# Moving a softmax reciprocal behind the next mask, and two rotary-table builds on GpSimd to later steps

## The diff under test

In the last stage the reciprocal of a tile is taken one step later, directly behind the next tile's mask and ahead of whatever else VectorE does in that step. In the first stage the second half of the keys' tables is made at step 7 instead of 6, and the queries' tables at step 14 instead of 10. No arithmetic changes.

```diff
-    KEY_GAINS, QUERY_GAINS = (1, 6), 10
+    KEY_GAINS, QUERY_GAINS = (1, 7), 14
...
             for s in range(FIRST, END):
                 if 0 <= s < S_:
                     masked(s)
+                if 1 <= s <= S_:
+                    reciprocal(s - 1)
                 if s in round_at:
                     rope(round_at[s])
...
                 if expert_at(TAKE_AT, s) is not None:
                     take(expert_at(TAKE_AT, s))
-                if 0 <= s < S_:
-                    reciprocal(s)
```

## The computation

```python
    x = x + s * g                      # after layer 0: attention a (normed heads) and attention b, experts
    xn = _layernorm(x, axis=-1)
    s = _L1_attn_ref(xn, ...)          # 16 heads, 4 key heads, window 64 and 32 front keys
    g = _silu(_L1_ffn_ref(xn, ...))    # 8 experts, top 2
    x = x + s * g

# in layer 0, attention a: layernorm per head with gain and bias, then the rotary embedding
        k = _layernorm(k, kn_g, kn_b)
        k = k * cos + _rotate_half(k) * sin
# in layer 1
        scores = scores + mask[None, None, :, :]
        attn = jax.nn.softmax(scores, axis=-1)
        out = jnp.einsum('bhqk,bhkd->bhqd', attn, v)
```

## Where the time went without the edit

| | |
|---|---|
| time, median of 3 runs | 531.61 us (531.51 to 532.15) |
| profiled execution, its time | 533.27 us |
| profiled execution, span of the slowest core (core 0) | 531.3 us |
| spans of all cores | 525.9 to 531.3 us |
| TensorE busy over the span | 498.1 us (94%) |
| VectorE / ScalarE / GpSimd busy | 396.6 / 336.5 / 256.4 us |
| core 0, 490 to 516 us: TensorE / VectorE / ScalarE busy of 26.00 | 24.75 / 13.72 / 12.72 us |
| core 0, 516 to 531.3 us: TensorE / VectorE / ScalarE busy of 15.30 | 9.73 / 4.63 / 6.68 us |

### One profiled run, no edit

The page is one execution under the profiler, slowest core; times in us unless marked ns, Lnnn a source line. Parts: engine busy times, 40 slices in busy tenths (PEclk is TensorE's granted clock), DMA queues, the critical chain, the costliest instruction groups (busy, mean ns, idle before and its releaser), DMA issues.

```text
span 531.3 us, 10393 instructions; the slowest of 8 cores (525.9 to 531.3 us)
## 1 busy us (share of the span) xinstructions
PE 498.1 (94%) x3500; PEld 446.5 (84%) x3500; DVE 396.6 (75%) x1001; ACT 336.5 (63%) x816; POOL 256.4 (48%) x278
## 2 busy tenths in 40 slices
PE   2888989999999999999999999999999998989995
PEld 2677879989899899798889899999999997577774
DVE  4797788566797796978987537778998897575452
ACT  2777776584786985877865546657666662235453
POOL 1208493052284564746461004666678763324351
PEclk9999999999999999999999999888899999899999
DMA  5642100300301503000013015988768730000000
GB/s 163 179 143 91 39 2 2 100 1 0 101 2 44 176 1 101 2 1 0 2 41 126 33 41 168 314 263 262 225 233 249 244 108 1 1 0 2 1 1 18
DMA packets 24599, 46.23 MB, mean 87 GB/s; under 512 B 3666, under 2 KB 17388, under 8 KB 24548
## 3 DMA queue, kind: packets, MB, share of 16 engines
q1 hardware_dynamic: 24548, 45.58, 27.7%
HBM read 45.35 MB, written 0.22 MB: 86 GB/s over the span
## 4 chain that ended last, share of the span: by engine, by line
PE 75%; DVE 11%; ACT 5%; issue 4%; POOL 2%; DVEq 2%; DMA 1%; ACTq 0%; POOLq 0%
PE g_banks L65 8%; PE g_banks L67 8%; PE g_banks L66 8%; PE l_psO L65 4%; PE l_psP L654 4%; PE l_psO L67 4%; PE l_psO L66 4%; PE e_psY L65 3%; PE l_psJ L65 3%; PE l_psJ L67 2%; PE l_psJ L66 2%; PE e_psY L66 2%; PE e_psY L67 2%; PE l_psJ L1446 2%; PE l_psJ L695 2%
## 5 line engine op out<-in xcount | busy, mean ns | idle before, releaser
L2155 POOL TENSOR_TENSOR e_gl<-e_gf,e_gh 128x212 fp32r<-128x212 f32 x56 | 47.9, 858 | 61.5 <-ACT e_gh L1985 61.2
L851 ACT ACTIVATE l_pr<-l_pr,l_nm 120x964 f32<-120x964 f32 (+4 forms) x56 | 56.1, 1001 | 20.4 <-DVE l_nm L1037 20.4
L1037 DVE CUSTOM_DVE_ANT_0 l_pr<-g_banks,g_mask 120x964 f32<-120x964 f32 (+3 forms) x48 | 55.3, 1152 | 12.0 <-PE g_banks L67 11.8
L65 PE MATMUL l_psO<-l_pth,l_vh 128*128 128x240 f32 (+1 forms) x192 | 56.7, 295 | 1.0 <-DVE l_ptl L1043 0.9
L859 ACT ACTIVATE l_pth<-l_psP 128x480 fp32r<-128x480 f32 (+2 forms) x78 | 39.6, 540 | 27.2 <-PE l_psP L654 27.1
L67 PE MATMUL g_banks<-e_xth,e_ulo 128*128 128x212 f32 x200 | 56.5, 283 | 0.0
L66 PE MATMUL g_banks<-e_xtl,e_uhi 128*128 128x212 f32 x200 | 56.5, 282 | 0.0
L65 PE MATMUL g_banks<-e_xth,e_uhi 128*128 128x212 f32 x200 | 56.2, 281 | 0.0
L66 PE MATMUL l_psO<-l_ptl,l_vh 128*128 128x240 f32 (+1 forms) x192 | 53.1, 277 | 0.0
L67 PE MATMUL l_psO<-l_pth,l_vl 128*128 128x240 f32 (+1 forms) x192 | 53.1, 276 | 0.0
L1979 ACT ACTIVATE e_th<-g_banks 128x212 f32<-128x212 f32 x56 | 19.4, 348 | 46.4 <-PE g_banks L67 42.4
(11 more groups left out here) (316 smaller groups left out, 1621.7 us busy)
## 6 DMA issues: line engine op xcount, KB each, us to landing
g_w_raw<-in_w_experts SPq DMA_DIRECT2D x28, 768.0 KB, 6.0
c_w_raw<-in_w_experts SPq DMA_DIRECT2D x8, 384.0 KB, 6.7
c_raw<-in_w_qkv_c SPq DMA_DIRECT2D x8, 328.0 KB, 6.2
l_wraw<-in_w_qkv_b SPq DMA_DIRECT2D x4, 512.0 KB, 4.4
l_woraw<-in_w_o_b SPq DMA_DIRECT2D x4, 512.0 KB, 5.1
l_wraw<-in_w_qkv_a SPq DMA_DIRECT2D x4, 512.0 KB, 6.7
l_woraw<-in_w_o_a SPq DMA_DIRECT2D x4, 512.0 KB, 4.7
c_lr<-in_lora SPq DMA_DIRECT2D x12, 112.0 KB, 5.6
```

Source lines behind the costliest of these rows:

```text
L65: pe.matmul(out, wh, xh, start=start, stop=False)
L851: act.activation(x, x, ACT.Exp, scale=-1.0, bias=nm[0:r, c:c + 1], accum_out=rs[0:r, s:s + 1]).then_inc(probs, 1)
L1037: dve.tensor_tensor_reduce(out=pr[0:r, s % NPR, 0:n], in0=psS[0:r, 0:n], in1=m, scale=-1.0, scalar=BIG, op0=ALU.add, op1=ALU.min, accum_ou ...
L2155: pool.tensor_tensor(gl[:, n % G4, :], gf[:, n % G4, :], gh[:, n % G4, :].bitcast(F32), ALU.subtract).then_inc(g_lo, 1)
```

## Expected

TensorE was taken to bound the last stage (busy 24.75 of 26.00 us). Rotary rounds, 472 to 475 us and the end gave about 0.9 us, the first stage zero: 531.6 less 0.9 gives 530.7 us, 8 in 10 between 529.6 and 532.0.

## On the chip

New time over old: 0.9978, so close to no change.

The changed kernel takes 529.76 us (median of 12 runs) against 531.43 us for the kernel before (12 runs beside them). The medians are 1.67 us apart; the ratio, taken over the fast runs alone (one run of the changed kernel, 544.40 us, was slow), is 0.9978 with a 95% interval of 0.9968 to 0.9989, which is 1.2 us less, between 0.6 and 1.7 us. The profiled execution took 528.95 us; its slowest core spans 527.1 us.

A forecast was written before the change was run, and what follows sets the result against it.

The forecast's parts named there:

- faster by over 0.2%: Whole kernel: the forecast's case of a time lower by more than 0.2%, chance 0.43.
- within 0.2%: Whole kernel: the forecast's case of a time changed by no more than 0.2%, chance 0.42.
- In the first stage the effect is zero: First stage, moved tables: nothing waits for the tables before group 4, so their move was put at zero.
- The queries' block at step 14 costs nothing: First stage: the 7.0 us block delays the weights' low part some 3.6 us, but TensorE wants it only around 132 us.
- Most of VectorE's 9.6 us of waiting covers time in which the next scores are not there: Last stage: VectorE waits 9.6 us for the exponential in 13 places, mostly while the next scores are not there yet.
- About 0.5 us near the end: End of last stage: masks running ahead remove about 0.5 us of waiting before two reciprocals and the last queries' copy.
- 0.1 us for each of three rotary rounds and 0.1 to 0.2 us around 472 to 475 us: Last stage: 0.1 us gained per rotary round, another 0.1 to 0.2 us where the mask holds up scores two steps later.

## Afterwards

### Why the prediction was right in its range and wrong in its terms

The forecast was 530.7 us, 0.9 us less, from the last stage alone; measured were 529.76 us against 531.43, a ratio of 0.9978 (0.9968 to 0.9989), 1.2 us less. The direction and the rough size held, but the sum was put together from the wrong terms, and that it came near is partly luck: it had about 0.3 us too much in the last stage and nothing of the first stage's 0.4 to 0.5 us. The interval lies on both sides of a change of 0.2%, so the measurement does not decide between "faster by over 0.2%" and "within 0.2%".

**The main cause.** The gain has two parts, each of which stands alone. Taking each softmax reciprocal behind the next mask instead of ahead of it gives 0.63 us in the last stage (52.40 to 51.77 us from the first mask to the output projection, with that part made alone). Making the second half of the keys' tables one step later gives 0.42 to 0.47 us in the first stage (267.14 to 266.72 us with the tables alone moved, 266.67 in the changed kernel, medians of the cores). Together that is about 1.1 us.

**"In the first stage the effect is zero": this step failed.** It looked for a reader of the tables and for work queued behind them on GpSimd, and found none that TensorE waits for. That was right, but not the whole of what GpSimd does to the others. While GpSimd works on operands in SBUF (the on-chip memory of both engines), a VectorE operation that reads two inputs from SBUF can be held up. Before, VectorE's rotary products of step 6, the step in which the second half of the keys' tables was made, took 1.40 and 1.07 us beside the tables; with the tables a step later both take 0.69 us. VectorE is behind there, so the mask that follows comes 0.87 us earlier and TensorE's wait of 0.97 us for it vanishes; later VectorE's low parts of the weights meet the moved tables (2.07 us against 1.62) and 0.44 us is lost again. With 7.5 us of fills put into GpSimd's queue in the same place the two products stayed at 0.69 us, although the rotary addition was held back by 1.5 us (31.75 us behind the first mask; 30.24 in the changed kernel, 31.81 in the kernel before); with products of SBUF operands in place of the fills they took 1.51 and 1.63 us and the stage became 269.4 us. The queue's order is thus ruled out. The clue stood in the trace of the kernel before: the same operation took 0.69 us with GpSimd idle and 1.40 us with it busy.

The Trainium skill states this on "SBUF — State Buffer", section "SBUF: two separate sides": a VectorE operation with two SBUF inputs and a GpSimd operation that reads SBUF take turns on one pair of ports, and the one that starts second is blocked for the whole of the other. The runs agree in the main. The product that started at 67.85 us met a table operation that ended at 68.70; 0.85 us of waiting and 0.69 of work would be 1.54 us, and it took 1.40. The fills, which read nothing, slowed nothing, and VectorE's subtraction with one operand in PSUM, the matmul results' memory (L1043), takes 1.21 us for two pieces with GpSimd busy and 1.20 with it idle. On who loses, the order of the starts is no sure guide when they are close (last section).

**"The queries' block at step 14 costs nothing": held.** The weights' low part behind it came 2.34 us later, counted from the first mask, and TensorE did not wait for it. The prediction had put that delay at 3.6 us, since it took the block's 7.03 us from step 10, where two of its operations were themselves held up (1.01 and 0.79 us instead of 0.46 each); at step 14 it took 6.15 us. One rotary product was slow beside the weights' low part (1.27 us at 119.70 us), and step 17's mask was 0.48 us later than its neighbours; at step 19 that had been absorbed. With the keys' half moved and the queries' tables left at step 10 the stage took the same 266.7 us.

**"Most of VectorE's 9.6 us of waiting covers time in which the next scores are not there": held.** VectorE's wait ahead of the reciprocals fell to 2.4 us, 7.2 us less, its wait ahead of the masks for TensorE's scores grew from 3.1 to 9.9 us, and the stage gained 0.63 us.

**"About 0.5 us near the end": held.** Deferring only the last six reciprocals gave 0.42 us. There masks and exponentials took turns while ScalarE still had the copy of the last queries ahead of it; with the full change that copy came 0.64 us earlier, counted from the stage's first mask.

**"0.1 us for each of three rotary rounds and 0.1 to 0.2 us around 472 to 475 us": too large, and the second term that missed.** Up to the mask of tile 22 the stage gained 0.20 us (43.05 to 42.85 us behind the first mask), not 0.4 to 0.5.

The profiled spans, 531.3 and 527.1 us, must not be taken for the effect: 3.3 us of the difference lie between the two attention stages, where the change touches nothing, at granted clocks of 0.94 and 0.97.

### What to carry to other kernels

Work on GpSimd that nobody waits for is not free: see which VectorE operations with two SBUF inputs run beside it, and compare each one's duration there with the same operation's elsewhere in the trace. Put long GpSimd operations beside VectorE work that reads PSUM. In a pipeline of mask, exponential and reciprocal, take the reciprocal behind the next mask if nobody needs it sooner, but size the gain by the few steps in which the next scores are ready and waiting, not by the idle time in front of it.

### What the runs showed of the hardware

- A product of two SBUF operands on VectorE (128x512, f32) takes 0.69 us alone and up to 1.63 us beside a steady row of GpSimd products of 1.29 us; the weights' low part in two pieces of 128x256 takes 0.88 us alone and 2.73 us beside them.
- The loss goes either way. With the queries' tables at step 10 behind the moved keys' half, GpSimd lost: two short operations took 1.10 us instead of 0.60, and VectorE kept its 0.68 us. In the kernel before, the weights' low parts ahead of step 9's mask (two operations, 1.41 us alone) and a table operation of 0.46 us start almost together. On six cores GpSimd starts 0.06 to 0.08 us behind, takes 1.0 us, and VectorE 1.62; on the other two it starts 0.05 to 0.06 us behind, keeps its 0.46 us, and VectorE takes 1.94. Those two are the cores whose first stage is 0.3 us longer (267.4 us); with the reciprocals alone moved they are four of eight, and GpSimd starts 0.06 us behind on cores of both kinds.
- 13 GpSimd fills of 128x512 took 7.54 us and left VectorE alone.
- The end of the program has two levels, and TensorE's clock makes them. From the projection's start to the end it is 8.0 us on 38 of the 64 cores traced, and 8.6 to 9.1 us on the other 26, with 0.45 us more ahead of the projection. Each of the 26, and none of the 38, has a stretch at a granted clock of 0.50 (1.2 of 2.4 GHz) that begins 1.3 to 2.2 us ahead of the projection. Core 5 of the kernel before, that stretch and then from the projection to the end:

```profile
515.17:518.58 3.41, 3.41 (x13) 2.75 (x13) 0.76 (x2) 2.24 (x7) 0.00 (x0) 0.50 0.00 0
517.22:525.92 8.70, 4.30 (x17) 3.05 (x16) 2.10 (x6) 0.46 (x1) 0.00 (x0) 0.89 0.09 25
```

  It is found with and without the change (before, one core of eight; after, four), so the comparisons here keep to like cores. TensorE's waits for ScalarE shortly before, 0.59 us among them, are there on cores of both kinds; what decides which core falls is open.
- The moved reciprocals may make such stretches more frequent. In the timed runs behind the two ratios the mean granted clock was 0.998 or more on 30 of 88 core spans with the reciprocals alone moved, on 50 of 96 with the tables alone moved, and on 85 of 152 in the kernel before. That would explain why the reciprocals' ratio gives 0.4 us and not 0.63; it is not shown.
